# A gated cross-attention and expert block: the first attention's value weights in two halves, with the values of two batches computed before the second half of the context is transposed

### What is the reference?

```python
B, SQ, _ = x.shape                       # x is layer-normed twice on the way in
q = (xn @ w_q).reshape(B, SQ, 16, 64)
kv = context @ w_kv                      # (8, 120, 128) @ (128, 2048)
k, v = jnp.split(kv, 2, axis=-1)         # w_v is the second half of w_kv's columns
attn = jax.nn.softmax(einsum('bqhd,bkhd->bhqk', q * SCALE, k))
out = einsum('bhqk,bkhd->bqhd', attn, v).reshape(B, SQ, 1024) @ w_out + b_out
```

### What does the change do?

The load of `w_v` becomes two loads of 512 columns, each with a semaphore of its own, and a unit of `v0` or `split` waits for its half only. In the schedule, the four `v0` units of batches 0 and 1 go ahead of `ctxT` 1, and are ordered by half of the weights; `stats` of the first half of `x` comes behind `ctxT` 1, as it did.

```diff
-    schedule += [("ctxT", 0), ("split", "w_v", 0), ("split", "w_v", 1), ("ctxT", 1)]
-    schedule += [("v0", 0, 0), ("v0", 0, 1), ("stats", X0, 0), ("v0", 1, 0), ("v0", 1, 1)]
+    schedule += [("ctxT", 0), ("split", "w_v", 0), ("v0", 0, 0), ("v0", 1, 0), ("split", "w_v", 1)]
+    schedule += [("v0", 0, 1), ("v0", 1, 1), ("ctxT", 1), ("stats", X0, 0)]
...
+        loaded_w_v = [sem(f"loaded_w_v{p}") for p in range(2)]
...
             load(ctx_tok[:, 0:HB], t["ctx_1024"][0:HB].rearrange("b s c -> s b c"), "ctx_0")
-            load(w_kv[:, INNER:], t["L0_xattn_w_kv"][:, INNER:], "w_v")
+            for p in range(2):
+                at = slice(INNER + INNER // 2 * p, INNER + INNER // 2 * (p + 1))
+                sp.dma_start(w_kv[:, at], t["L0_xattn_w_kv"][:, at]).then_inc(loaded_w_v[p], 16)
             load(ctx_tok[:, HB:B], t["ctx_1024"][HB:B].rearrange("b s c -> s b c"), "ctx_1")
...
-                    wait_loaded(act, name)
+                    if name == "w_v":
+                        act.wait_ge(loaded_w_v[i], 16)
+                    else:
+                        wait_loaded(act, name)
                     nc.scalar.copy(hi[:, at], raw[:, at]).then_inc(hi_ready, 1)
...
                     _, b, p = item
-                    first("w_v")
+                    if b == 0:
+                        pe.wait_ge(loaded_w_v[p], 16)
                     wait_read(pe, ("ctxT", b // HB))
```

More of the change, by code:

```diff
@@ L458, in flamingo_kernel @@
         loaded = {}
-        for name in ("ctx_0", "ctx_1", "x", "w_v", "w_k", "w_q", "w_out", "cols", "w1", "w2", "we1", "we2", "wqkv1",
+        for name in ("ctx_0", "ctx_1", "x", "w_k", "w_q", "w_out", "cols", "w1", "w2", "we1", "we2", "wqkv1",
                      "router", "rows", "b_out", "gates", "be1", "xs_clear"):
             loaded[name] = sem(f"loaded_{name}")
+        loaded_w_v = [sem(f"loaded_w_v{p}") for p in range(2)]
         zeroed = sem("zeroed")
```

### Where does the old version spend its time?

One profiled execution on the slowest core, in us unless ns is written; L12 is line 12 of the kernel. 1 busy time (PEld: TensorE's weight loads), 2 busy tenths in 40 slices (PEclk: granted clock), 3 DMA queues, 4 the chain that ended last, 5 costly groups with the idle time before them and its releaser, 6 DMA issues.

```text
span 297.5 us, 6260 instructions
## 1 busy us (share of the span) xinstructions
PE 277.2 (93%) x2157; PEld 238.8 (80%) x2157; DVE 190.9 (64%) x607; ACT 166.4 (56%) x354; POOL 96.2 (32%) x144
## 2 busy tenths in 40 slices
PE   1999998899999999999999999997899999999996
PEld 0477876688877887898988897787679889999986
DVE  2797969488899998347757587636857722432106
ACT  2494349878867668323543643869326632566470
POOL 1167005558856433010651131100101710155520
PEclk9999999999999999999999999999999999999999
DMA  7693100089900000270000000000000157911132
GB/s 183 220 307 21 3 0 2 1 235 227 181 9 2 1 2 0 48 275 2 0 2 0 0 3 0 3 0 0 2 1 2 54 178 207 295 41 40 35 99 71
DMA packets 20431, 20.49 MB, mean 69 GB/s; under 512 B 2002, under 2 KB 14954, under 8 KB 20401
## 3 DMA queue, kind: packets, MB, share of 16 engines
q1 hardware_dynamic: 18992, 18.09, 21.7%
q0 software_dynamic: 1120, 1.88, 3.1%
q10 hardware_dynamic: 288, 0.13, 0.2%
HBM read 15.86 MB, written 4.24 MB: 68 GB/s over the span
## 4 chain that ended last, share of the span: by engine, by line
PE 69%; DVE 17%; issue 5%; POOL 4%; DMA 2%; ACT 2%; SPq 0%; DVEq 0%; POOLq 0%
PE bank L1258 12%; PE bank L1437 10%; PE bank L1231 7%; PE bank L1232 7%; PE bank L1233 7%; PE bank L1425 5%; PE bank L1418 5%; DVE xhat_sb L914 3%; PE bank L1216 3%; DVE sum_sb L851 3%; PE bank L1176 3%; POOL p_sb L649 2%; PE bank L1187 2%; DMA ctx_tok_sb<-in_ctx 2%; DVE negmax_sb L840 2%
## 5 line engine op out<-in xcount | busy, mean ns | idle before, releaser
L792 ACT ACTIVATE hT_sb<-bank,cols_sb 128x512 f32<-128x512 f32 x72 | 48.6, 688 | 53.1 <-PE bank L1233 52.6
L649 POOL TENSOR_TENSOR p_sb<-p_sb,recip_sb 128x480 f32<-128x480 f32 x32 | 31.6, 987 | 45.5 <-DVE recip_sb L854 45.5
L1153 DVE SCALAR_TENSOR_TENSOR x_sb<-bank,wts_sb,x_sb 128x128 f32<-128x128 f32 x96 | 27.1, 343 | 26.6 <-PE bank L1437 17.0
L1258 PEld LDWEIGHTS bank<-we_sb,hT_sb 128*128 128x128 f32 x320 | 37.1, 192 | 1.2 <-issue 0.5
L1258 PE MATMUL bank<-we_sb,hT_sb 128*128 128x128 f32 x320 | 37.9, 276 | 0.0
L701 POOL TENSOR_TENSOR rstd_sb<-veps_sb,minus_half_sb 128x4 f32<-128x4 f32 (+1 forms) x11 | 11.0, 998 | 66.1 <-DVE veps_sb L906 65.8
L1437 PE MATMUL bank<-w_sb,hT_sb 128*128 128x128 f32 x256 | 31.5, 276 | 0.0
L1437 PEld LDWEIGHTS bank<-w_sb,hT_sb 128*128 128x128 f32 x256 | 30.4, 192 | 1.2 <-issue 0.4
L802 ACT ACTIVATE p_sb<-bank,bias_t_sb 128x128 f32<-128x128 f32 x60 | 17.0, 370 | 16.3 <-PE bank L1418 16.3
L692 POOL DMA_INDIRECT ys_hbm<-w_kv_sb,targets_sb x15 | 14.4, 957 | 30.8 <-DVE w_kv_sb L823 30.5
L1187 PE MATMUL bank<-ident_sb,p_sb 128*120 128x128 f32 x128 | 19.7, 280 | 2.7 <-POOL p_sb L649 2.4
(11 more groups left out here) (217 smaller groups left out, 608.3 us busy)
## 6 DMA issues: line engine op xcount, KB each, us to landing
xs_hbm<-col_rows_sb SPq DMA_DIRECT2D x1, 2145.0 KB, 17.8
we_sb<-in_L_ffn_We SPq DMA_DIRECT2D x1, 2048.0 KB, 8.8
w_sb<-in_L_ffn_We SPq DMA_DIRECT2D x8, 256.0 KB, 3.6
w_after_sb<-in_L_ffn_We SPq DMA_DIRECT2D x7, 256.0 KB, 4.2
w_kv_sb<-in_L_xattn_w_kv SPq DMA_DIRECT2D x2, 512.0 KB, 6.7
w_sb<-in_L_ffn_w SPq DMA_DIRECT2D x1, 1024.0 KB, 9.9
w_kv_sb<-xs_hbm SPq DMA_DIRECT2D x15, 65.0 KB, 3.4
x_sb<-in_x SPq DMA_DIRECT2D x1, 512.0 KB, 7.1
```

The lines of the kernel that those rows point to most:

```text
L649: nc.gpsimd.tensor_tensor(p0[j % 4], p0[j % 4], recip0[:, j % 2, :].unsqueeze(2) .broadcast_to([128, HG, SK]), ALU.mult).then_inc(probs_re ...
L792: nc.scalar.activation(hT[:, u % 2, c, :], ps(item)[:, :], ACT.Relu if n == 1 else ACT.Silu, bias=cols[:, col:col + 1]).then_inc(read(item ...
L1153: last = nc.vector.scalar_tensor_tensor(out=x[:, b, :], in0=ps(key)[:, C * i:C * (i + 1)], scalar=w, in1=x[:, b, :], op0=ALU.mult, op1=ALU ...
L1258: last = nc.tensor.matmul(ps(key)[:, C * i:C * (i + 1)], hT[:, unit_at[(n, p, e)] % 2, c, 128 * i:128 * (i + 1)], we2[:, e, c, :], start=( ...
```

### How long did it take before?

| what | value |
| --- | --- |
| median of three runs | 299.18 us |
| profiled execution: its span | 297.5 us |
| TensorE busy over the span | 277.2 us (93%) |
| VectorE / ScalarE / GpSimd busy | 190.9 / 166.4 / 96.2 us |
| TensorE idle until the second half of the context lands | 2.51 us, to 7.87 us |
| ScalarE's first split of `w_v` starts, once `w_v` has landed | 6.76 us |
| eight matmuls of L1282 (values of batches 0 and 1) | 8.72 us to 14.06 us |
| TensorE idle before the key product at L1231 | 0.72 us, released by VectorE's `kT` copy |

### What did the forecast say?

VectorE's chain of norms was taken to bound the first 27 us, TensorE the rest: 299.2 + 3.3 (delayed transposes) + 2.0 (clock fall) = 304.5 us, range 302.0 to 306.2; without the fall 302.5 us.

### Faster or slower?

The kernel now needs 1.4% more time.

The changed kernel took 304.08 us (median of 6 runs, 302.28 to 304.37) against 299.26 us before (6 runs): a ratio of 1.0138, 95% interval 1.0109 to 1.0166. It is slower by 4.8 us. The profiled execution is the shortest of the six: 302.28 us, with a span of 300.6 us and a mean granted TensorE clock of 0.994. The other five took 303.68 to 304.37 us at a mean clock of 0.982 to 0.989; no trace of these five was kept, so this trace shows 3.1 us of the loss and not all of it.

A forecast was written before the change was run, and what follows sets the result against it.

The forecast's parts named there:

- The limit: First 27 us: VectorE's context copy, both layer norms and GpSimd powers set the pace; filling TensorE's idle 2.5 us gains nothing.
- The delay of 3.3 us: Second context transposes behind eight value matmuls end near 12.3 us instead of 8.94 us; VectorE's chain shifts 3.3 us later.
- The last group: Last xhat group, shifted against GpSimd's splits, takes 1.13 us instead of 3.08; with a 1.3 us delay, ends at 298.6 us.
- the second term: TensorE idles about 6 us from near 25 us; its clock falls (60%), and 4 us at half speed cost 2.0 us.

### Why was the prediction right in its main cause, and where a step missed?

The main cause of the 4.8 us is that the second transposes of the context now stand behind eight value matmuls, and VectorE's chain of layer norms stands behind its copy of them. The norms don't read the context; VectorE takes the copy first because its list has it first. In the trace of a 302.28 us execution of the changed kernel (the first trace below), VectorE's second context copy moved from 8.97 us to 11.69 us, its first key copy from 26.75 us to 29.87 us, and the end of TensorE's wait for the key banks from 27.45 us to 30.57 us. In a second trace, of a 304.64 us execution, the key copy came at 31.14 us. With the new order alone and one load of the value weights the kernel took 305.24 us (ratio 1.0198); with only the statistics taken ahead of the context copy on VectorE, and TensorE's work unchanged, the distance from context copy to key copy fell from 18.18 to 15.63 us. In that second trace falls of TensorE's clock make up the rest of its loss; for the median execution itself no trace was kept.

- **The limit was read rightly.** The prediction said that up to 27 us VectorE's norms and not TensorE set the pace, so that filling TensorE's idle 2.5 us with value products wins nothing. Seven traces besides that of before bear it out: in six of them the key copy follows the context copy at 18.15 to 18.20 us, and only with the statistics moved does the distance shrink.
- **The delay of 3.3 us** was near: 3.12 us in the first trace of the change, 31.14 - 26.75 = 4.39 us in the second. It was put together from a clock rise 4.3 us after work begins and a chain that only shifts, and that it is so near the first trace is in part luck: there the context copy came 11.69 - 8.97 = 2.72 us later and the chain grew by 0.40 us. In the first trace the clock rose after about 3.3 us of value matmuls, and the eight took 5.23 us; in the second they took 6.49 us. In the kernel before these matmuls lay off the chain; in the changed one the moment of the clock's rise moves the context copy (11.69 us, then 12.99 us). The Trainium skill (TensorE: Matmul & The Clock Gate, Part 1) calls the low level the default, which activity releases; the spacing of 0.85 us that becomes 0.43 us agrees.
- **The chain doesn't only shift.** The prediction left out 0.4 us: the weight split on GpSimd now falls on the first group of normalizations (2.10 us instead of 1.12 us) instead of on a small addition (0.74 us where it takes 0.17 us otherwise). The last group, which the prediction named as a way to a time that isn't slower if it fell to 1.13 us, took 3.08 us as before.
- **The step that failed is the second term, 2.0 us for a fall of the clock.** The prediction had TensorE run out of work near 25 us, wait 6 us for the key banks and then run at half speed where it is the limit. TensorE stopped at 18.3 us already, for 4.16 us, at a value product whose PSUM bank held columns that VectorE had not yet read. The clock did fall, from about 22.8 to 26.2 us, but TensorE then had the rest of VectorE's delay to catch up in: it still waited 0.26 us at the keys, so the fall cost 0. In the second trace it lasted from 22.0 to 28.8 us or so and cost little: the first scores of the attention start 45.49 - 40.87 = 4.62 us later than before, 0.23 us beyond the key copy's 4.39 us. With the pauses filled by matmuls nobody reads, the clock stayed at 1.00 there, and the time was 304.42 us, no lower.
- **What stood in its place.** The total came near 304.5 us by other parts, so that its nearness is luck as far as the second term goes. In the second trace of the change, 304.64 us with a span 5.4 us above that of before, 4.39 us are VectorE's delay with its late clock rise, 0.23 us the low clock after the pause, and 0.7 us a late fall of the clock, near 213 us (from the first value product of the second attention to the end, 90.25 us against 89.57 us before). Such a late fall shows in six of eight traces, for 0.7 to 3.3 us, and not in the first trace of the change, which is why that one is only 3.1 us over. In three of the six it came behind one wait of TensorE of 1.83 us; the next wait, 1.40 us before, then shrank to 0.33 to 0.50 us and took up part of the loss, which was 0.7 to 0.9 us. In the other three it came behind the second wait, and cost 1.5 to 3.3 us. Runs of the kernel before go up to 301.61 us at a mean clock of 0.994 too, so falls of the clock aren't the change's own; where they lay in those runs no trace shows, and whether the delay makes them more frequent stays open.
- **The split load** was given no price. Two half loads with the old order took 301.61 us (ratio 1.0055): in its trace the second context half landed at 9.34 us instead of 7.87 us. Under the new order nothing waits for that landing, and the value matmuls start 0.95 us earlier (6.00 us instead of 6.95 us), so there it is a gain.

### What carries over to other kernels?

Before filling an idle engine, look for who waits for the work that the filler pushes back: TensorE's 2.5 us of idle time cost nothing, while behind it stood the transposes, and behind these 18 us of VectorE work that TensorE then had to wait for. In a list that all engines walk in one order, cheap items that a long chain on another engine stands behind go first, bulk products that nobody waits for go last; and where the chain doesn't need the item, it can go ahead of it, as with the statistics first (302.38 us). Where work at the start of a kernel runs at the low clock, putting it on the chain also puts the time of the clock's rise there.

### What did the runs show of the hardware?

- Two loads of 256 KB instead of one of 512 KB delayed what was queued behind them. The second context half was issued at 2.23 us instead of 1.76 us; it landed 6.5 to 7.2 us after its issue in six traces with half loads, 6.1 and 6.5 us in two with one load. With the old order, from 4 to 6 us, the queues moved 187 GB/s instead of 240. The cause (smaller rows, more packets) wasn't taken apart.
- The same four normalizations on VectorE took 1.12 us alone, 2.10 us with a GpSimd split of 1.29 us started just ahead of them (16.07 against 16.12 us). The Trainium skill (SBUF — State Buffer, Who interferes with whom) describes a port pair that GpSimd shares with VectorE in its two-port modes: the first to issue holds it for the whole instruction, and the other is blocked. The trace agrees: the added 1.0 us lies in one of the four instructions, 1.33 us against some 0.34 us for the others.
- TensorE's low clock (0.50) came back in mid-kernel: in or behind pauses of 4.14 to 4.16 us that end at 22.45 to 24.16 us, and between 211 and 218 us behind a single wait of 1.83 us (three traces) or behind that and a second of 1.4 us (three more). In the trace of before and the first of the change both these waits stand, and the clock stayed at 1.00 there.
